# Layer-1 features made in the first set-up, keys spread by GpSimd inside the first attention, and values formed directly from the keys

### What is the reference?

```python
x = x + attention0(layernorm(x), ctx)     # 16 heads: q = x Wq, k = ctx Wk, v = ctx Wv (head width 64); softmax over 77 keys; out @ Wo
x = x + ffn0(layernorm(x))                # product-key experts (top 8 of 64 sums, 4 heads) + silu(x Wg) * (x Wu) @ Wd
# attention1: 16 heads of width 8, values = keys = ctx, query = layernorm(x)
z = einsum('nshd,ed->nshe', t, fm_w) + fm_b            # t: ctx or query
feature = concatenate([exp(z), exp(-z)], -1)           # 16 per head, for values, keys and query
attn = softmax(einsum('nqhd,nkhd->nhqk', fq, fk) / sqrt(128))
x = x + einsum('nhql,nlhd->nqhd', attn, fv).reshape(N, S, 256) @ fc_w.T + fc_b
x = x + moe(layernorm(x))                 # gate of 64 experts, top 8 in 4 of 8 groups, plus a shared expert
```

### What does the change do?

The normalization of the first set-up is split between VectorE (12 tiles) and GpSimd (4), and its inverse deviation is a power on GpSimd. x is loaded ahead of the weights of the fold. The layer-1 feature weights are spread and the context features computed in the first set-up. In the first attention, GpSimd spreads one half-batch of layer-1 keys behind its multiplication of each of the first eight tiles. `feature_values` replaces `feature_setup`: its matmuls take keyT as the stationary operand, so that their result is value itself. For this, keyT and the exponentials of a tile hold two halves of 8 heads, 616 columns padded to 640 each. Two loads move to the first set-up. The diff, cut (lines of `feature_setup` taken out are not all shown, the new function stands whole):

```diff
+HALF_HEADS = HEADS // 2
+HALF_KEYS, HALF_PADDED = HALF_HEADS * KEYS, PADDED_KEYS // 2
...
+def place(head):
+    return head // HALF_HEADS * HALF_PADDED + head % HALF_HEADS * KEYS
+def halves(columns):
+    return columns.rearrange("p (s c) -> p s c", s=2)
+def heads_of(columns):
+    return halves(columns)[:, :, 0:HALF_KEYS].rearrange("p s (h k) -> p s h k", k=KEYS)
 
...
-        nc.gpsimd.memset(exps[:, :, ALL_KEYS:PADDED_KEYS], 0.0).then_inc(padded, 1)
+        nc.gpsimd.memset(exps[:, :, :].rearrange("p n (s c) -> p (n s) c", s=2)[:, :, HALF_KEYS:HALF_PADDED], 0.0).then_inc(padded, 1)
         for n in range(TILES):
             pool.wait_ge(inverse_ready, n + 1)
-            e = by_head(exps[:, n % EXPS, 0:ALL_KEYS])
-            nc.gpsimd.tensor_tensor(e, e, inverse[:, n % EXPS, :].unsqueeze(2).broadcast_to([P, HEADS, KEYS]), ALU.mult).then_inc(probs_ready, 1)
+            e = heads_of(exps[:, n % EXPS, :])
+            over = inverse[:, n % EXPS, :].rearrange("p (s h) -> p s h", s=2).unsqueeze(3).broadcast_to([P, 2, HALF_HEADS, KEYS])
+            nc.gpsimd.tensor_tensor(e, e, over, ALU.mult).then_inc(probs_ready, 1)
+            if beside:
+                beside(n)
...
-                    first += n // PER_BATCH * ALL_KEYS
+                    first += n // PER_BATCH * key_stride
...
-                last = nc.scalar.activation(exps[:, n % EXPS, KEYS * h:KEYS * h + KEYS], scores_bank[n % 2][bank][:, KEYS * i:KEYS * i + KEYS],
+                last = nc.scalar.activation(exps[:, n % EXPS, place(h):place(h) + KEYS], scores_bank[n % 2][bank][:, KEYS * i:KEYS * i + KEYS],
...
-            nc.vector.tensor_reduce(sums[:, n % EXPS, :], by_head(exps[:, n % EXPS, 0:ALL_KEYS]), AX, ALU.add).then_inc(sums_ready, 1)
+            nc.vector.tensor_reduce(sums[:, n % EXPS, :].rearrange("p (s h) -> p s h", s=2), heads_of(exps[:, n % EXPS, :]), AX, ALU.add).then_inc(sums_ready, 1)
...
-        features=dict(fm=[P, 8], fb=[P, 1], fcT=[P, 2, D], by16=[P, 8], by8=[P, 16], sign=[P, 1], fcb=[P, D]),
+        features=dict(fm=[P, 8], fb=[P, 1], by8=[P, 16], sign=[P, 1], by16=[P, 8]),
+        sims=dict(ffn_wq=[P, SIM_HEADS, D], keysT=[P, SIM_HEADS, SUBKEYS]),
+        output=dict(fcT=[P, 2, D], fcb=[P, D]),
...
+class Layer1:
+    PIECES = BATCH * FEATURE_CHUNKS
+    def __init__(self, m, early, features):
+        self.early, self.features = early, features
+        self.keyT = m.sb("keyT", [P, BATCH * PADDED_KEYS])
+        self.spread, self.signed_bias = m.sb("spread", [P, FEATURE_CHUNKS * P]), m.sb("signed_bias", [P, 1])
+    def spread_weights(self, nc, dve, minus_fm, minus_ready, spread_ready):
+        fm, fb, by8, sign = (self.early.tensors["features"][n] for n in ("fm", "fb", "by8", "sign"))
+        self.early.wait(dve, "features")
+        nc.vector.tensor_scalar(minus_fm[:, :], fm[:, :], -1.0, None, ALU.mult).then_inc(minus_ready, 1)
+        dve.wait_ge(minus_ready, 1)
+        s4 = self.spread[:, :].rearrange("p (h s e) -> p h s e", h=HEADS, s=2)
+        for s, w in enumerate((fm, minus_fm)):
+            nc.vector.tensor_tensor(s4[:, :, s, :], w[:, :].unsqueeze(1).broadcast_to([P, HEADS, 8]),
+                                    by8[:, :].unsqueeze(2).broadcast_to([P, HEADS, 8]), ALU.mult)
+        nc.vector.tensor_tensor(self.signed_bias[:, :], fb[:, :], sign[:, :], ALU.mult).then_inc(spread_ready, 1)
+    def spread_key(self, tt, n):
+        by16 = self.early.tensors["features"]["by16"]
+        k5 = self.keyT[:, :].rearrange("p (b s c) -> p b s c", b=BATCH, s=2)[:, :, :, 0:HALF_KEYS].rearrange("p b s (h k) -> p b s h k", k=KEYS)
+        f4 = self.features[:, :, :].rearrange("p c (b k) -> p c b k", b=BATCH)
+        b, ch = n // FEATURE_CHUNKS, n % FEATURE_CHUNKS
+        tt(k5[:, b, ch, :, :], f4[:, ch, b, :].unsqueeze(1).broadcast_to([P, HALF_HEADS, KEYS]),
+           by16[:, :].unsqueeze(2).broadcast_to([P, HALF_HEADS, KEYS]), ALU.mult)
...
             sp.dma_start(wk[:, :], io["Wk"]).then_inc(k_loaded, 16)
+            sp.dma_start(x[:, :, :], io["x"]).then_inc(x_loaded, 16)
             for w, name in ((wqT, "WqT"), (wo, "Wo")):
                 for half in range(2):
                     rows = slice(64 * half, 64 * half + 64)
                     sp.dma_start(w[rows, half:HEADS:2, :], io[name][rows]).then_inc(fold_loaded, 16)
-            sp.dma_start(x[:, :, :], io["x"]).then_inc(x_loaded, 16)
             sp.dma_start(ident[:, :], io["ident"]).then_inc(ident_loaded, 16)
-            early.load(sp)
+            early.load(sp, ("sims", "output", "ffn", "gating"))
 
         @block.gpsimd
         def _(pool):
             nc.gpsimd.memset(eps[:, :], EPS).then_inc(eps_ready, 1)
-            nc.gpsimd.memset(valueT[:, :, ALL_KEYS:PADDED_KEYS], 0.0).then_inc(padded, 1)
+            nc.gpsimd.memset(minus_half[:, :], -0.5).then_inc(half_ready, 1)
+            pads = [t.rearrange("p (n c) -> p n c", c=HALF_PADDED)[:, :, HALF_KEYS:HALF_PADDED]
+                    for t in (layer1.keyT[:, :], valueT[:, :, :].rearrange("p b c -> p (b c)"))]
+            nc.gpsimd.memset(pads[0], 0.0)
+            nc.gpsimd.memset(pads[1], 0.0).then_inc(padded, 1)
+            pool.wait_ge(half_ready, 1)
+            pool.wait_ge(moments_ready, 1)
+            nc.gpsimd.tensor_scalar(variance[:, :], moments[:, :, 1], EPS, None, ALU.add).then_inc(variance_ready, 1)
+            pool.wait_ge(variance_ready, 1)
+            nc.gpsimd.tensor_tensor(rstd[:, :], variance[:, :], minus_half[:, :].broadcast_to([P, TILES]), ALU.pow).then_inc(rstd_ready, 1)
+            pool.wait_ge(rstd_ready, 1)
+            for t in range(DVE_TILES, TILES):
+                last = scale(nc.gpsimd.tensor_scalar, t)
+            last.then_inc(pool_scaled, 1)
...
+            pe.wait_ge(spread_ready, 1)
+            for ch in range(CH):
+                nc.tensor.matmul(turn_banks[ch][:, 0:CTX], layer1.spread[:, P * ch:P * ch + P], ctxT[:, :], start=True, stop=True).then_inc(z_ready, 1)
...
-            norm.tensor(pe)
+            pe.wait_ge(features_ready, CH)
+            for g in range(4):
+                if 4 * g < DVE_TILES:
+                    pe.wait_ge(dve_scaled, g + 1)
+                else:
+                    pe.wait_ge(pool_scaled, 1)
+                if g >= 2:
+
+                    pe.wait_ge(xn_kept, g - 1)
+                for i in range(4):
+                    last = nc.tensor.transpose(turn_banks[g % 2][:, P * i:P * i + P], xn[:, 4 * g + i, :], ident[:, :])
+                last.then_inc(xn_turned, 1)
...
+            early.load(act, ("features",))
+            act.wait_ge(eps_ready, 1)
+            nc.scalar.activation(first_exp[:, :], eps[:, :], ACT.Exp)
             for n in range(16):
                 act.wait_ge(proj, n + 1)
                 nc.scalar.activation((kT, vT)[n % 2][:, n // 2, :], banks[n % NB][:, 0:CTX], ACT.Copy).then_inc(kv_kept, 1)
-            act.wait_ge(eps_ready, 1)
-            norm.scalar_deviation(act)
+            for ch in range(CH):
+                act.wait_ge(z_ready, ch + 1)
+                nc.scalar.activation(layer1.features[:, ch, :], turn_banks[ch][:, 0:CTX], ACT.Exp, bias=layer1.signed_bias[:, 0:1]).then_inc(features_ready, 1)
             keys = keyT[:, :].rearrange("p (b h k) -> p b h k", b=BATCH, h=HEADS)
...
-            norm.scalar_keep(act)
-            keep_turned(nc, act, value, banks, turned, turned_kept, TURNS)
+            for g in range(4):
+                act.wait_ge(xn_turned, g + 1)
+                nc.scalar.activation(xnT[:, 512 * g:512 * g + 512], turn_banks[g % 2][:, :], ACT.Copy).then_inc(xn_kept, 1)
+            for t in range(0, TURNS, 2):
+                act.wait_ge(turned, t + 1)
+                nc.scalar.activation(value[:, 4 * D * t:4 * D * t + 4 * D], banks[t % NB][:, :], ACT.Copy).then_inc(act_turned, 1)
...
+            def dve_scale(t):
+                scaled = scale(nc.vector.tensor_scalar, t)
+                if t % 4 == 3:
+                    scaled.then_inc(dve_scaled, 1)
+
+            layer1.spread_weights(nc, dve, minus_fm, minus_ready, spread_ready)
             dve.wait_ge(x_loaded, 16)
-            norm.vector_moments(dve)
-            values = valueT[:, :, 0:ALL_KEYS].rearrange("p b (h k) -> p b h k", h=HEADS)
+            for t in range(TILES):
+                last = nc.vector.bn_stats(stats[:, t, :], x[:, t, :])
+            last.then_inc(stats_ready, 1)
+            dve.wait_ge(stats_ready, 1)
+            for t in range(TILES):
+                last = nc.vector.bn_aggr(moments[:, t, :], stats[:, t, :])
+            last.then_inc(moments_ready, 1)
+            dve.wait_ge(rstd_ready, 1)
+            for t in range(FIRST_TILES):
+                dve_scale(t)
             for h in range(HEADS):
                 n = 4 * (h // 2) + 2 + h % 2
                 dve.wait_ge(folded, n + 1)
-                nc.vector.tensor_copy(values[:, :, h, :], banks[n % NB][:, 0:CTX].rearrange("p (b k) -> p b k", b=BATCH)).then_inc(values_kept, 1)
```

(135 more changed lines are left out.)

73 lines of the change are left out of this document (30 added, 43 removed).

### What does the profiler show before the change?

One profiled execution on the slowest core, in us unless ns is written; L12 is line 12 of the kernel. 1 busy time (PEld: TensorE's weight loads), 2 busy tenths in 40 slices (PEclk: granted clock), 3 DMA queues, 4 the chain that ended last, 5 costly groups with the idle time before them and its releaser, 6 DMA issues. The chain is left out here.

```text
span 851.9 us, 13163 instructions
## 1 busy us (share of the span) xinstructions
PE 783.4 (92%) x4368; PEld 646.5 (76%) x4368; DVE 682.1 (80%) x1820; ACT 474.7 (56%) x1091; POOL 139.6 (16%) x153
## 2 busy tenths in 40 slices
PE   6989998989999999998778999729999999999997
PEld 4758886768888888888746888717888888888885
DVE  2588876378988978887258887577999999999997
ACT  4798853745434433442069885515666666666664
POOL 0044440212001010100005443001111111111110
PEclk9999997989999999999999999659999999999999
DMA  9000000065454564546100000107667676676762
GB/s 299 13 1 1 1 1 26 1 192 141 150 169 129 171 163 155 168 124 196 27 2 0 2 1 1 38 17 161 151 147 162 139 167 148 149 160 146 160 152 68
DMA packets 64723, 87.33 MB, mean 103 GB/s; under 512 B 38544, under 2 KB 48528, under 8 KB 58128
## 3 DMA queue, kind: packets, MB, share of 16 engines
q1 hardware_dynamic: 64368, 85.82, 39.3%
q10 hardware_dynamic: 288, 0.68, 0.2%
HBM read 66.04 MB, written 20.45 MB: 102 GB/s over the span
## 5 line engine op out<-in xcount | busy, mean ns | idle before, releaser
L1217 ACT ACTIVATE f1e_hid_hi<-f1e_hid 128x512 fp32r<-128x512 f32 x132 | 83.4, 632 | 70.7 <-DVE f1e_hid L1265 66.8
L1269 DVE TENSOR_TENSOR f1e_hid_lo<-f1e_hid,f1e_hid_hi 128x512 fp32r<-128x512 f32 x132 | 99.6, 755 | 0.1
L1255 DVE TENSOR_TENSOR f1e_scaled<-f1e_gate,f1e_comb 128x512 f32<-128x512 f32 x128 | 91.4, 714 | 4.0 <-DMA f1e_comb<-comb_rows 3.4
L1210 ACT ACTIVATE f1e_gate<-f1e_g 128x512 f32<-128x512 f32 x132 | 78.2, 593 | 24.1 <-PE f1e_g L1138 22.0
L1265 DVE TENSOR_TENSOR f1e_hid<-f1e_scaled,f1e_u 128x512 f32<-128x512 f32 x128 | 87.9, 687 | 4.5
L1129 POOL TENSOR_TENSOR f1e_w_lo<-f1e_raw,f1e_w_hi 128x384 fp32r<-128x384 f32 x31 | 33.7, 1088 | 266.6 <-ACT f1e_w_hi L1200 266.6
L944 DVE TENSOR_TENSOR f0t_mixed<-f0t_act_w,f0t_weight 128x512 f32<-128x512 f32 x64 | 42.4, 682 | 39.5 <-PE f0t_weight L737 39.5
L799 ACT ACTIVATE f0t_act_w<-f0t_feed 128x512 f32<-128x512 f32 x64 | 38.1, 597 | 62.5 <-PE f0t_feed L718 62.5
L737 PE MATMUL f0t_weight<-f0t_row_in,f0t_key_in 128*128 128x128 f32 x512 | 66.4, 280 | 6.5 <-DMA f0t_row_in<-slot_rows 6.4
L737 PEld LDWEIGHTS f0t_weight<-f0t_row_in,f0t_key_in 128*128 128x128 f32 x512 | 64.3, 196 | 9.4 <-DMA f0t_row_in<-slot_rows 7.5
L718 PE MATMUL f0t_feed<-main_xnT,early_downT 128*128 128x256 f32 x256 | 64.2, 401 | 3.7 <-ACT f0t_act_w L799 3.7
(11 more groups left out here) (218 smaller groups left out, 1744.0 us busy)
## 6 DMA issues: line engine op xcount, KB each, us to landing
f1e_comb<-comb_rows SPq DMA_DIRECT2D x64, 512.0 KB, 6.4
slot_keys<-f0t_key_out SPq DMA_DIRECT2D x16, 1024.0 KB, 3.9
f1e_raw<-in_pairs SPq DMA_DIRECT2D x32, 192.0 KB, 6.4
slot_rows<-f0t_row_out SPq DMA_DIRECT2D x16, 128.0 KB, 3.7
f0t_row_in<-slot_rows SPq DMA_DIRECT2D x128, 16.0 KB, 3.3
main_x<-in_x SPq DMA_DIRECT2D x1, 1024.0 KB, 10.2
early_downT<-in_downT SPq DMA_DIRECT2D x1, 1024.0 KB, 8.6
early_up<-in_up SPq DMA_DIRECT2D x1, 1024.0 KB, 10.5
```

The lines of the kernel that those rows point to most:

```text
L1210: nc.scalar.activation(gate[:, n % 2, :], g_bank[n % 2][:, :], ACT.Silu).then_inc(silu_ready, 1)
L1217: nc.scalar.activation(hid_hi[:, n % RING, :], hid[:, n % RING, :], ACT.Copy).then_inc(hi_ready, 1)
L1255: nc.vector.tensor_tensor(scaled[:, n % 2, :], gate[:, n % 2, :], comb[:, pair % 2, 512 * g:512 * g + 512], ALU.mult).then_inc(scaled_read ...
L1269: nc.vector.tensor_tensor(hid_lo[:, n % RING, :], hid[:, n % RING, :], hid_hi[:, n % RING, :].bitcast(F32), ALU.subtract).then_inc(lo_read ...
```

### What were the times without the change?

| what | value |
|---|---|
| median of 3 runs | 851.86 us |
| the profiled execution | 853.87 us, span 851.9 us |
| TensorE matmul busy | 783.4 us, 92% |
| VectorE busy | 682.1 us, 80% |
| ScalarE busy | 474.7 us, 56% |
| GpSimd busy | 139.6 us, 16% |
| mean granted clock of TensorE | 0.959 of full speed |

### What was expected?

The kernel was taken as a row of blocks, with nothing overlapping another block in the two set-ups, so shorter chains there shorten it. Sum: 851.9 - 16 - 5 + 0.5, about 831 us, 80% range 827.5 to 835 us.

### Did it help?

Change in run time: -1.7%.

The changed kernel takes 837.92 us (median of 4 runs, 836.48 to 838.07) where the kernel before took 851.86 us (851.73 to 852.98): 0.9826 of the time, 95% interval 0.9801 to 0.9851. Six executions on another chip gave a median of 836.92 us (836.53 to 839.55), 0.9833 of the time before there, interval 0.981 to 0.9856. The kernel is faster by 13.9 us. The forecast was 831 us with a range of 827.5 to 835 us, so the direction was right and the size was not.

The account below looks back on a forecast made before the run.

Parts of the forecast that it names:

- the chain: Old layer-1 set-up: VectorE's key spread (5.8 us), 16 products with copies (11.4 us), turning x, 40 transposes kept by ScalarE (5.0 us).
- the block's new length of 10 to 11 us: Layer-1 set-up, from 134 us on: statistics 1.2 us, deviation, scaling 4.2 us, about 8 us of ScalarE copies; gain about 16 us.
- the first set-up's gain of 5 us: First set-up: fold starts about 2 us earlier, VectorE's relief gives about 3 us more, and last copies are shared.
- The further 3 us for VectorE's relief: First set-up: VectorE has 12 scalings less between its 16 copies, eight before them and four on GpSimd, worth about 3 us.
- the first attention is not touched: First attention: eight pieces of about 1.1 us, 9 us in all, fit in GpSimd's 49.3 us of waits; 0 to 1 us allowed.
- the way to be slower: Attentions: halved VectorE sums and GpSimd multiplication make each VectorE-bound, 11 us or more longer, about 853 us; chance of slower 0.02.

### Why the direction was right and the size wrong

The kernel went from 851.86 to 837.92 us where 831 us was forecast. The main cause of the gain is the layer-1 set-up, which fell from 26.69 to 13.49 us; the blocks run one after the other, and the FFN behind it started 14.3 us earlier.

**What made the layer-1 set-up short: the direction was right, the chain only in part.** With the values formed in the old way again, by 16 products and 40 transposes, and all else as changed, the block took 18.34 us; direct values thus save 4.9 us. The other 8.4 us of the 13.2 came with inputs that are ready when the block begins. Before, the products started 7.2 us into the block (at 141.4 us of 134.2) and in the old-way run 1.65 us into it, which is 5.6 us. And before they ran for 11.4 us, with a clock of 0.50 in the first 5.6 us, where the old-way run needed 8.6 us at full clock, which is 2.8 us.

The forecast put VectorE's spread of the keys (5.8 us) at the head of the old chain. The trace before shows other waits there: TensorE stood until 137.6 us for the weights of the similarities, took 3.09 us for these at a clock of 0.50 where it takes 1.68 us at 1.00, and waited for ScalarE's copy of them until 141.4 us. Two loads moved ahead and a TensorE that does not stand still are thus a large part of the gain; what each gave alone was not run. The move of the spread to GpSimd is the smaller part: with the spread back on VectorE alone the block took 15.56 us, 2.1 us more. The whole kernel took longer in both runs than the block explains, 846.9 us with the old way and 842.49 us with the spread back, where the changed kernel would be near 838 us; part of that stays open.

**Failed step: the block's new length of 10 to 11 us.** The forecast summed ScalarE's copies, the statistics and the scaling, and took TensorE's products as gone, though the new form has 40 of its own. They are the bound: 80 records for 40 products, 0.22 us a product, 8.9 us in all, with 1.7 us of similarities ahead and 16 transposes between, fill 133.15 to 145.7 us. With transposes of one record each in their place, the block takes 9.0 us and ScalarE's waits fall from 3.1 to 0.2 us. The forecast's copies were also added up loosely: ten at 0.5 us and four at 0.54 us are 7.2 us and not 8. The gain was 13.2 us and not 16.

**Failed step: the first set-up's gain of 5 us.** It was 1.1 us (38.85 to 37.73 us). The forecast had the fold, the 32 products that make keys and values of width 128, start 2 us earlier because no square root stands before it. It did not. x, loaded ahead, took the DMA engines from Wv, which landed at 9.0 us in place of 6.6, so that the projections ended 3.0 us later, and two feature products then stand ahead of the fold for 1.0 us more. And the power that replaces the square root takes GpSimd 2.93 us, so that the inverse deviation came at 20.2 us where it had come at 20.7 us.

The run with x behind the weights again shows the first: Wv had landed by 6.5 us, the fold started at 16.5 us. It shows the second as well. The fold then stood for 5.8 us behind the scalings that wait for the power, and these started at 22.0 us, 1.3 us later than the inverse deviation was ready before the change with x as late; that block ended at 41.4 us. With ten of the copies ahead of that wait the block ended at 35.6 us. Each wait hid the other in the changed kernel. A third lay under them: x had landed at 8.7 us, but VectorE waited until 11.7 us for the small feature loads and took up the statistics at 12.4 us. No run puts the statistics first.

By the page "DMA: Bandwidth & Descriptors" of the Trainium skill, section "Queues, rings and completion order", each DMA engine goes round the queue rows it has work for, a whole packet at a time. By that rule Wv, on ScalarE's queue, shares the engines with what stands on SyncE's, and the later landing beside x agrees; why x takes more from it than the weights that stood there before is not shown.

The further 3 us for VectorE's relief did not come in full either. In the changed kernel the whole fold, 64 records for 32 products, took 9.2 us from its start to the transposes of x, at 0.13 us a record in its steady part, which is TensorE's pace: it stayed the same after VectorE's last scaling. Before, 12 of the records were done when the fold went on at 20.8 us, and the other 52 took 9.7 us, with a clock of 0.50 from 22 to 24 us. So the transposes of x started 0.7 us earlier (30.50 to 29.80 us), and the last copies, shared between two engines, gave the other 0.4 us.

**Right: the first attention is not touched.** The forecast allowed up to 1 us for GpSimd's eight pieces. They take 1.22 us each, lie in GpSimd's waits, and the block took 95.39 us with them and 95.39 us with them taken out (95.34 us in the kernel before). The page "SBUF — State Buffer" of the Trainium skill, section "SBUF: two separate sides", calls the port pair that VectorE and GpSimd share an exclusive lock, which a VectorE instruction in a two-port mode or with two SBUF inputs contends for, and which blocks the loser fully. By that rule the pieces could delay such instructions; here VectorE's busy time in the block is 75.24 us in both cases, so that no such cost shows.

**Right: the way to be slower did not come about.** The forecast's fear was that the two-part layout of the exponentials halves the speed of the sums and of GpSimd's multiplication. They took 1.43 and 2.25 us, as before.

In sum the forecast gave the two set-ups 21 us and they gained 14.3 us. That is 6.7 us of the 6.9 us between 831 and 837.9 us, and the range, drawn around the same sum, ended 2.9 us short.

### What carries over to other kernels?

When a stage gets a new form, price it on every engine and take the longest, and count records and not calls: a float32 product of 128 columns cost two records and 0.22 us here, a transpose of the same size one and 0.11 us. A stage in which TensorE waits can cost twice: before the change its waits at the head of the layer-1 set-up were followed by 9.4 us at a clock of 0.50, and both are gone now. A load moved ahead delays what shares the DMA engines with it, and a quicker first step gains only if nothing else is due at the same moment; look for the second-latest wait before booking a gain, and for what an engine does ahead of the step that the load was moved for. Work put behind an engine's own step, in waits that the trace shows to be longer than it, can be free.

### What was not expected of the hardware?

- A power of 128x16 elements on GpSimd took 2.93 us, where an addition of the same shape took 0.27 us. The square root on ScalarE that it replaced took 0.31 us with 1.28 us for its table, and a reciprocal of 0.25 us.
- The granted clock in a fixed stretch of the FFN, 20 to 30 us after its start, varied between 0.74 and 1.00 over the traces, and the block between 279.7 and 285.3 us, though the change does not touch it. In one profiled execution, with transposes in place of the layer-1 products, the FFN block was 4.6 us longer, as much as the 4.5 us gained ahead of it.
- Five loads of 0.5 to 8 KB on ScalarE's queue, issued between 1.7 and 4 us, took 7.1 to 7.7 us each to land, so that the last was there at 11.7 us, 3 us behind the 1 MB of x, issued at 1.2 us on the other queue.
